# Four conditioned transformer layers on eight cores: table openings, split first loads, value banks and dummy matmuls

### What does this kernel compute?

```python
# x: (2, 1024, 256) float32, cond: (2, 256)
x = L0(x, cond)  # HGRN: gated linear scan with ternary weights, then a gated ternary MLP
x = L1(x, ...)   # dense attention (16 heads of 16) and a dense GELU MLP
x = L2(x, ...)   # the same with ternary weights and activations rounded to 8 bits
x = L3(x, ...)   # dense attention with one head of 256, then a dense GELU MLP
# layers 1 and 2:
qkv = (h @ Wqkv + bqkv).reshape(B, L, 3, H, HD)
attn = softmax(einsum('blhd,bmhd->bhlm', q, k) * HD ** -0.5)
out = einsum('bhlm,bmhd->blhd', attn, v).reshape(B, L, D)
x = x + gate * (out @ Wproj + bproj)
x = x + gate2 * (gelu(h2 @ W1 + b1) @ W2 + b2)
```

### What does the change do?

Four things. ScalarE's program opens with an activation of one column, in the function that it uses first, in eleven stage functions (`attention` had such an opening before). In `attention_rows` the two chunks' values get PSUM banks of their own, their bias is added by GpSimd in `attention` as it copies them, ScalarE reads the second chunk's values, and the first queries and two of the six last key loads are issued from ScalarE's queue. Eight dummy matmuls stand behind the first turn of a stage and sixteen at the end of a stage, in the places shown. The ten at the end of `attention_rows` wait for the last low halves and write to another bank.

```diff
+def open_table(nc, m, act, func):
+    m.act_chain.link(act, nc.scalar.activation(m.opened[:, :], m.ones[:, 0:1], func))
+WARM_TURNED, WARM_STAGE_END = 8, 16
# opened with Abs: hgrn_gates; with Exp: attention (as before), wide_attention;
# with Copy: hgrn_scan, ternary_mlp, attention_rows, projection, dense_mlp,
# wide_rows, own_projection, own_mlp
+            open_table(nc, m, act, ACT.Copy)
...
# ternary_mlp (dense_mlp, projection and own_mlp alike; projection only if dense)
             turn_rows(0)
+            keep_warm(nc, m, 0, WARM_TURNED)
...
# end of TensorE's program in ternary_mlp, projection, dense_mlp, own_projection
+            keep_warm(nc, m, 0, WARM_STAGE_END)
...
# attention_rows
+    def value_out(c, t):
+        at = (4 + 2 * (c % 2)) * BANK + t * D
+        return m.ps[:, at:at + D]
...
             write_pair(1, 0)
-            stacks.load_first_queries(sp, 0)
             write_pair(1, 1)
             sp.wait_ge(*qk_out[0].upto(64))
-            stacks.load_first_keys(sp, 1)
+            stacks.load_first_keys(sp, 1, range(4))
...
-            for c in range(CH):
+            for c in range(CH - 1):
                 v_outputs(c)
...
# end of ScalarE's program
+            act.wait_ge(*qk_out[0].upto(32))
+            stacks.load_first_queries(act, 0)
+            act.wait_ge(*stacks.preset.upto(2))
+            act.wait_ge(*qk_out[0].upto(64))
+            stacks.load_first_keys(act, 1, (4, 5))
+            c = CH - 1
+            for t in range(CT):
+                act.wait_ge(*v_mm.upto(2 * c + t // 2 + 1))
+                nc.scalar.activation(m.v[:, c * CT + t, :], value_out(c, t), ACT.Copy,
+                                     scale=1.0 if dense else dq[:, c % 2, t:t + 1]).then_inc(v_ready.sem, 1)
...
# TensorE, v_products
-                if c:
-                    pe.wait_ge(*v_ready.upto(CT * c))
+                if c and not dense:
+                    pe.wait_ge(*dq_ready.upto(c + 1))
...
             turn(0)
-            if dense:
-                keep_warm(nc, m, 0, 8)
+            keep_warm(nc, m, 0, WARM_TURNED)
...
-            keep_warm(nc, m, 6, WARM_ROWS)
+            pe.wait_ge(*qk_low.upto(4 * CH))
+            keep_warm(nc, m, 0, WARM_ROWS)
...
# attention, GpSimd
-                    ins = pool.tensor_copy(v_st[:, i % 2, t, :, 0:HD], v[...])
+                    ins = pool.tensor_tensor(v_st[:, i % 2, t, :, 0:HD], v[...], m.srow[:, part]..., ALU.add)
```

More of the change, by code:

```diff
@@ L1180, in later_reads @@
                     later.read_row(act, j, fill_bank(("row", j)))
+            open_table(nc, m, act, ACT.Abs)
             rest.magnitudes(act)
@@ L2195, in attention_rows @@
     w = [m.w[:, a:a + n].rearrange("p (k n) -> p k n", k=KD) for a in ((at, QKV_LOW_AT[1]) if dense else (at,))]
-    vb = m.srow[:, 0:D]
     c0 = COLS[f"L{layer}_qk"][0]
     qk_bias = [m.cols[:, c0 + i:c0 + i + 1] for i in range(4)]
+    def value_out(c, t):
+        at = (4 + 2 * (c % 2)) * BANK + t * D
+        return m.ps[:, at:at + D]
     with nc.Block() as block:
@@ L2276, in v_outputs @@
                 p = c % 2
-                if c == 0:
-                    dve.wait_ge(*rows_in.upto(ROW_LOADS))
                 for t in range(CT):
                     dve.wait_ge(*v_mm.upto(2 * c + t // 2 + 1))
-                    psv = m.ps[:, 4 * BANK + t * D:4 * BANK + (t + 1) * D]
+                    psv = value_out(c, t)
                     if dense:
-                        ins = nc.vector.tensor_tensor(m.v[:, c * CT + t, :], psv, vb, ALU.add)
+                        ins = nc.vector.tensor_copy(m.v[:, c * CT + t, :], psv)
                     else:
-                        ins = nc.vector.scalar_tensor_tensor(m.v[:, c * CT + t, :], psv, dq[:, p, t:t + 1], vb, ALU.mult, ALU.add)
+                        ins = nc.vector.tensor_scalar(m.v[:, c * CT + t, :], psv, dq[:, p, t:t + 1], None, ALU.mult)
                     ins.then_inc(v_ready.sem, 1)
@@ L2393, in v_products @@
                         pairs = [(high[:, p, k, toks], w[0][:, k, cols]) for k in range(KD)]
-                    mm = split_products(nc, m.ps[:, 4 * BANK + t * D:4 * BANK + (t + 1) * D], pairs)
+                    mm = split_products(nc, value_out(c, t), pairs)
                     if t % 2:
@@ L2467, in load, with load_first_keys, load_first_queries @@
         self._keys(sp, i % STACKS, hg, slice(0, L), cols, self.arrived[i % STACKS])
-    def load_first_keys(self, sp, c):
+    def load_first_keys(self, eng, c, parts=range(6)):
         cols = slice(c * HALF, (c + 1) * HALF)
-        self._keys(sp, 0, place(0)[1], cols, cols, self.first_in)
-    def load_first_queries(self, sp, c):
+        self._keys(eng, 0, place(0)[1], cols, cols, self.first_in, parts)
+    def load_first_queries(self, eng, c):
         cols = slice(c * HALF, (c + 1) * HALF)
-        self._queries(sp, 0, place(0)[1], cols, cols, self.arrived[0] if c else self.first_in)
+        self._queries(eng, 0, place(0)[1], cols, cols, self.arrived[0] if c else self.first_in)
     def _rows(self, half, blk, hg, odd, cols):
@@ L2487, in _queries, with _keys @@
                 sp.dma_start(self.q[at:at + HD, s, :, to], self._rows(half, 0, hg, odd, cols)).then_inc(arrived.sem, 16)
-    def _keys(self, sp, s, hg, to, cols, arrived):
-        for odd in range(2):
-            for r, half in enumerate((0, 1, 0)):
+    def _keys(self, sp, s, hg, to, cols, arrived, parts=range(6)):
+        for part in parts:
+            odd, r = divmod(part, 3)
+            for half in ((0, 1, 0)[r],):
                 at = HALF_ROWS * odd + r * HD
@@ L2510, in attention @@
     w_high, = S("w_high")
-    pair_mm, pair_read, qk_out1 = S("pair_mm", "pair_read", "qk_out1")
+    pair_mm, pair_read, qk_out1, rows_in = S("pair_mm", "pair_read", "qk_out1", "rows_in")
     negated, = S("negated")
@@ L2633, in _ @@
             pool.wait_ge(*ones_set.upto(2))
+            pool.wait_ge(*rows_in.upto(0))
             for i in range(NG):
@@ L2645, in _ @@
                 for t in range(TB):
-                    ins = pool.tensor_copy(v_st[:, i % 2, t, :, 0:HD],
-                                           v[:, b * TB + t, hg * HG * HD:(hg + 1) * HG * HD].rearrange("p (j d) -> p j d", j=HG))
+                    part = slice(hg * HG * HD, (hg + 1) * HG * HD)
+                    ins = pool.tensor_tensor(v_st[:, i % 2, t, :, 0:HD], v[:, b * TB + t, part].rearrange("p (j d) -> p j d", j=HG),
+                                             m.srow[:, part].rearrange("p (j d) -> p j d", j=HG), ALU.add)
                     if t < TB - 1:
@@ L2876, in high_piece @@
                 nc.scalar.activation(m.w[:, at:at + n], raw_weights(m)[:, at:at + n], ACT.Copy).then_inc(w_high.sem, 1)
-            m.act_chain.link(act, nc.scalar.activation(max_t[:, 0, 0:1], m.ones[:, 0:1], ACT.Exp))
+            open_table(nc, m, act, ACT.Exp)
             for pair in range(FIRST_PAIRS):
@@ L3228, in _ @@
                     turn(c)
+                if c == 0:
+                    keep_warm(nc, m, 0, WARM_TURNED)
                 if c >= 2:
                     down(c - 2)
+            keep_warm(nc, m, 0, WARM_STAGE_END)
         @block.scalar
@@ L3747, in four_layers @@
         m.unshift = sb("unshift", [P, 1])
+        m.opened = sb("opened", [P, 1])
         m.w = sb("w", [P, 2 * WL_COLS], BF16)
```

### What did one profiled run look like?

One profiled execution on the slowest core, in us unless ns is written; L12 is line 12 of the kernel. 1 busy time (PEld: TensorE's weight loads), 2 busy tenths in 40 slices (PEclk: granted clock), 3 DMA queues, 4 the chain that ended last, 5 costly groups with the idle time before them and its releaser, 6 DMA issues. The chain is left out here.

```text
span 924.7 us, 16310 instructions; the slowest of 8 cores (912.2 to 924.7 us)
## 1 busy us (share of the span) xinstructions
PE 675.4 (73%) x5017; PEld 320.2 (35%) x5017; DVE 658.7 (71%) x1373; ACT 537.8 (58%) x674; POOL 257.0 (28%) x246
## 2 busy tenths in 40 slices
PE   1234574245778999999975896799999998476875
PEld 0112332122544333333333384333333333244544
DVE  3576766876775899999616458599999952787622
ACT  4867864125934388777871632347777786254432
POOL 1121336345643004000002644310540000354433
PEclk9997677557988799999996997999999999768898
DMA  8994000012025101000002202510100000221000
GB/s 250 332 321 164 21 1 1 0 54 95 1 80 134 35 2 36 2 2 2 2 2 44 104 1 74 149 36 2 36 2 2 2 2 1 47 102 41 1 1 12
DMA packets 18467, 50.75 MB, mean 55 GB/s; under 512 B 3904, under 2 KB 10957, under 8 KB 15950
## 3 DMA queue, kind: packets, MB, share of 16 engines
q1 hardware_dynamic: 18376, 49.70, 17.5%
q10 hardware_dynamic: 8, 0.00, 0.0%
HBM read 45.16 MB, written 4.47 MB: 54 GB/s over the span
## 5 line engine op out<-in xcount | busy, mean ns | idle before, releaser
L2852 ACT ACTIVATE arena<-ps 128x1024 f32<-128x1024 f32 x256 | 247.8, 1023 | 76.2 <-PE ps L2714 75.7
L2800 DVE TENSOR_REDUCE arena<-ps 128x1 f32<-128x512 f32 x448 | 275.8, 682 | 12.5 <-PE ps L2684 10.8
L2730 PE MATMUL ps<-arena 128*32 128x256 f32 x2048 | 159.3, 391 | 3.6 <-ACT arena L2852 1.4
L2684 PE MATMUL ps<-arena 48*128 48x512 bf16 x480 | 152.3, 387 | 3.9 <-DVE arena L2797 2.4
L2714 PE MATMUL ps<-arena 49*128 49x512 bf16 x512 | 115.8, 383 | 4.7 <-ACT arena L2852 4.1
L2684 PEld LDWEIGHTS ps<-arena 48*128 48x128 bf16 x480 | 40.8, 93 | 129.8 <-issue 126.5
L2012 POOL TENSOR_TENSOR arena<-arena,neghalf 128x4 f32<-128x4 f32 (+1 forms) x12 | 16.9, 1407 | 244.7 <-DVE arena L1975 109.7
L2146 PE MATMUL ps<-arena,w 128*128 128x512 bf16 (+1 forms) x244 | 58.7, 403 | 14.6 <-DVE arena L2138 12.8
L2730 PEld LDWEIGHTS ps<-arena 128*32 128x32 f32 x2048 | 43.5, 108 | 69.6 <-issue 64.2
L2646 POOL COPY arena<-arena 128x64 f32<-128x64 f32 x64 | 11.6, 237 | 162.4 <-PE ps L2730 162.2
L1401 PE MATMUL ps<-ident,arena 128*128 128x128 f32 x108 | 20.3, 347 | 49.6 <-DVE arena L1297 18.1
(11 more groups left out here) (396 smaller groups left out, 1200.6 us busy)
## 6 DMA issues: line engine op xcount, KB each, us to landing
arena<-in_ada_w SPq DMA_DIRECT2D x6, 1536.0 KB, 22.3
arena<-in_w SPq DMA_DIRECT2D x7, 1024.0 KB, 11.6
arena<-qk SPq DMA_DIRECT2D x72, 64.0 KB, 2.2
qk<-arena SPq DMA_DIRECT2D x16, 256.0 KB, 2.5
arena<-in_cond_w SPq DMA_DIRECT2D x1, 3584.0 KB, 14.1
arena<-in_w SPq DMA_DIRECT2D x3, 768.0 KB, 8.8
arena<-in_w SPq DMA_DIRECT2D x1, 2048.0 KB, 24.4
arena<-in_ada_w SPq DMA_DIRECT2D x1, 1792.0 KB, 10.2
```

The lines of the kernel that those rows point to most:

```text
L2684: return nc.tensor.matmul(m.ps[:, bank:bank + BANK], q_st[rows, s, j // 2, q * P:(q + 1) * P], k_st[rows, s, j // 2, half * BANK:(half + 1 ...
L2730: mm = nc.tensor.matmul(m.ps[32 * j:32 * j + 32, PV_BANK + cols.start:PV_BANK + cols.stop], v_st[:, h // 2 % 2, t, j, :], prob[:, step % S ...
L2800: nc.vector.tensor_reduce(maxes[:, h % 2, col, half:half + 1], m.ps[:, bank:bank + BANK], AX.X, ALU.max).then_inc(maxed.sem, 1)
L2852: nc.scalar.activation(prob[:, step % SLOTS, 2 * r:2 * r + 2, :].rearrange("p j n -> p (j n)"), m.ps[:, (2 + 2 * r) * BANK:(4 + 2 * r) * B ...
```

### How fast was the old version?

| | |
|---|---|
| time, median of 3 runs | 929.15 us (928.34 to 929.25) |
| profiled execution: its time, span of the slowest core | 926.23 us, 924.7 us (core 7) |
| spans of the other cores | 912.2 to 923.2 us |
| TensorE busy | 675.4 us, 73% |
| VectorE busy | 658.7 us, 71% |
| ScalarE busy | 537.8 us, 58% |
| GpSimd busy | 257.0 us, 28% |
| mean granted TensorE clock, core 7 | 0.883 |

### Did it help?

New time over old: 0.9919, so faster.

| | before | after |
|---|---|---|
| time, median of 4 runs | 928.75 us (926.19 to 929.25) | 920.72 us (920.11 to 921.47) |
| ratio, 95% interval | | 0.9919 [0.9899, 0.9940] |
| profiled execution: its time, slowest core's span | 926.23 us, 924.7 us | 921.02 us, 919.4 us |
| mean granted clock (share of full speed), cores 0 to 7 | 0.866 to 0.892 | 0.899 to 0.915 |

The kernel is 8.0 us (0.8%) faster. The costliest groups of the page of after: fifteen table loads, one at the start of each stage, stand on the opening's line (they answer to the earlier trace rows), and the dummies are now 283 matmuls.

What follows compares the result with a forecast made beforehand. It took each stage's first serial chain (transposes, ScalarE's read, VectorE's low half) to set the time where the change acts. 11 + 5 - 1.5 + 2 = 16.5 us, cut to 14.5 us, gave 914.5 us, range 907 to 923.

Steps and rivals of the forecast that it cites:

- stages bound later by something else: Pipelines bound later by VectorE or a DMA return some of the 16.5 us sum, leaving 14.5 us.
- 1.05 us in nine or ten stages: Stage starts: ScalarE's first read moves from about 2.65 to 1.6 us behind the barrier; about 11 us with two short stages.
- this chain sets the time whatever the busy shares say: Where the change acts in a stage: transposes, ScalarE's read and VectorE's low half, ahead of the first product, set the time.
- The step on the clock: Stage ends and starts: dummies fill idle stretches and raise the clock, 0.7 us in seven stages, 5 us.
- less 1.5 us for the eight dummies behind the first turn: Behind first turns: eight dummies cost nothing at full clock, up to 1 us where it is low; minus 1.5 us.
- The 0.23 us for a product at full clock: Stage whose first transfer is issued at 500.85: full-clock time claimed per product, put down to [rows 1].
- 0.32 us: Same stage: time of each of 18 products, which together took 5.81 us.
- the 8.18 us of idle time ahead: Idle stretch ahead of the turn at 501.04, which dummies at stage ends were to fill; clock given as 0.50 there.
- The rival of the prediction: Low-clock dummies delay first products in eight stages and ScalarE's transfer issues hold value reads: about 932 us; slower 0.05.
- The row stage, 2 us: Two row stages: loads moved to ScalarE's queue and values not waiting for eviction give 1 us each, 2 us.
- The other half of the rival: Row stages: ScalarE's transfer issues hold its last value reads; part of the slower case, about 932 us, chance 0.05.

### Why the prediction had the direction and forecast too much

The time was forecast at 914.5 us, in a range of 907 to 923 us, and came out at 920.72 us: 8.0 us were gained where the forecast had 14.5 us. The forecast added up 11 us for table loads that a one-column activation (the "opening") starts at a stage's barrier, 3.5 us for dummy matmuls that were to raise TensorE's clock, and 2 us for the row stages, and took 2 us off for stages bound later by something else. The main cause of the gain is the set of table loads taken off the first chain of a stage (3.4 us when they were the only edit, ratio 0.9963 [0.9946, 0.9981]). With the openings and the new row stage together, and no new dummies, the kernel was at 921.65 us (0.9940 [0.9919, 0.9962], 5.6 us). The dummies alone gave 2.3 us (0.9975 [0.9956, 0.9994]); what they add in the changed kernel is not shown, since its interval [0.9899, 0.9940] overlaps the one without them. The main cause of the shortfall is that the 11 us of the openings were three times what was measured, and that attention, for which the sum had nothing, became longer by about 4 us.

**The step that missed: "1.05 us in nine or ten stages", 11 us for the openings.** What happens at one opening was read rightly: the load now runs from the barrier on, and from the start of the turn (TensorE's transposes) to ScalarE's read of it the second projection needs 0.73 us in place of 2.00 us. The cost of an opening was read rightly too: the loads took 1283 ns in the mean of the fifteen, and the column came right behind its load (500.60 us for 1.28 us, then the column at 501.89 us for 0.20 us). That this reaches the stage's end was assumed, by the sentence that this chain sets the time whatever the busy shares say. With the openings as the only edit it did reach it in the second projection (-1.10 us), the wide attention (-1.12 us) and the first row stage (-0.98 us), and in part in the first projection (-0.69 us). It did not in the scan (57.03 and 57.02 us), in the second row stage (+0.15 us), in the wide row stage (-0.19 us), or in the last stage (+0.05 us). All stages but the two of attention were 4.4 us shorter in the mean over cores, where 11 us were booked. In the wide row stage the trace of both kernels names the next wait. Before:

```profile
848.41 2.46 DVE L3338 SCALAR_TENSOR_TENSOR fin<-X,own_flags,fin 128x512 f32<-128x512 f32 x3
849.13 1.28 ACT L2132 ACT_TABLE_LOAD   x1 [6.79 <-PE ps L1401]
850.43 1.09 ACT L2132 ACTIVATE arena<-ps 128x512 bf16<-128x512 f32 x2
851.13 1.29 DVE L2138 TENSOR_TENSOR arena<-ps,arena 128x512 bf16<-128x512 f32 x2 [0.25 <-ACT arena L2132]
```

After:

```profile
845.82 2.46 DVE L3371 SCALAR_TENSOR_TENSOR fin<-X,own_flags,fin 128x512 f32<-128x512 f32 x3
...
846.83 1.08 ACT L2143 ACTIVATE arena<-ps 128x512 bf16<-128x512 f32 x2
848.45 1.29 DVE L2149 TENSOR_TENSOR arena<-ps,arena 128x512 bf16<-128x512 f32 x2 [0.17 <-DVE fin L3371]
```

The stage's first turn starts at 847.97 us before and at 845.37 us after. The read comes 1.0 us earlier in the stage, 1.46 us behind the turn in place of 2.46 us. But VectorE takes the low half only when it is done with its own rows (`fin`): it had 0.25 us of idle time ahead of it before and still 0.17 us after, so the low half starts 3.08 us behind the turn in place of 3.16 us.

The last stage shows a second way to lose it. With the openings alone it stayed at 16.95 us, against 16.90 us: its first products come 2.85 us behind the turn's start in place of 3.42 us, but its mean granted clock was 0.77, no higher than before (0.78 and 0.79 in the two executions), and 0.50 in its first 6 us. The kernels in which it became shorter are those that have the dummies.

**The step on the clock: 0.7 us in each of seven stages, less 1.5 us for the eight dummies behind the first turn.** Its net of 3.5 us against 2.3 us measured (0.6 to 4.1 us by the interval) is fair, but that is luck in part, for the stages and the roles were wrong. The 0.23 us for a product at full clock, set against 0.32 us, stands in none of the rows that it was put down to. The trace of before shows it, and the 1.9 us for eight, in the dummies of the same shape at the end of the first row stage and at the start of attention (core 7; the timeline, then the two windows, with a granted clock of 1.00):

```profile
287.64 2.32 PE L159 MATMUL ps<-ones 128*128 128x512 bf16 x10
290.31 1.89 PE L159 MATMUL ps<-ones 128*128 128x512 bf16 x8 [0.34 <-PEq L2199]
```

```profile
287.64:289.96 2.32, 2.32 (x12) 0.88 (x9) 0.75 (x2) 0.00 (x0) 0.00 (x0) 1.00 0.25 58
290.31:292.20 1.89, 1.89 (x10) 0.75 (x12) 0.43 (x1) 1.45 (x2) 0.00 (x0) 1.00 0.24 56
```

The 0.32 us is of a stretch with a mean clock of 0.69 (505.64 to 511.45 us), not of 0.50; and the 0.50 is that of the turn and the wait behind it, while the 8.18 us of idle time ahead (492.86 to 501.04 us) had 0.67. The sixteen at the stage's end did fill part of that idle time, which is 4.73 us in the changed kernel, but on core 7 the turn behind them ran at 0.50 as before and took the same 1.94 us. The 0.7 us in seven stages was the author's estimate: with the dummies alone two stages became about 2 us shorter (-2.26 and -1.95 us), the first row stage 0.49 us, and the dense MLP and the second row stage 0.76 and 0.95 us longer.

The eight cost nothing where the clock was full: in the last stage the first product comes 2.84 us behind the turn's start with them and 2.85 us without. Where it was 0.50 they cost more than the 1 us allowed: on core 7 the first product of the dense MLP comes 5.15 us behind the turn's start in the changed kernel and 3.59 us without the new dummies. The gain is in two stages, the first projection (-2.26 us with the dummies alone) and the last stage (-1.95 us), and the eight that were booked as a cost are needed for it. Without them, the sixteen at stage ends kept, the projection was back at 19.5 us from 17.8 us, and the last stage at 16.9 us from 14.6 us; the kernel took 923.26 us (0.9969 [0.9938, 1.0001]). For the projection this is the weaker finding: with no new dummies at all it took 19.0 us in the mean, and 17.8 us on two of eight cores. In the last stage TensorE turned at a granted clock of 1.00 (0.63 us), then idled 2.22 us for the low half, and its 24 products took 5.28 us at a granted clock of 0.51; with the eight in this wait they took 2.78 us at 1.00. Whether the eight would do it without the sixteen was not tried.

The rival of the prediction, dummies at the low clock ahead of the first products, did happen. Start of the first ternary MLP, TensorE on core 7, before and then after; the granted clock from the turn to the first product is 0.50 in both:

```profile
200.01 1.94 PE L1789 MATMUL ps<-ident,arena 128*128 128x128 f32 x8 [9.69 <-PEq L1232]
...
203.70 4.42 PE L1815 MATMUL ps<-w,arena 128*128 128x512 bf16 x10 [1.75 <-ACT arena L1848]
```

```profile
200.41 1.94 PE L1797 MATMUL ps<-ident,arena 128*128 128x128 f32 x8 [9.70 <-PEq L1238]
...
202.14 3.62 PE L159 MATMUL ps<-ones 128*128 128x512 bf16 x8
...
205.55 2.31 PE L1823 MATMUL ps<-w,arena 128*128 128x512 bf16 x8
```

The eight took 3.62 us, and the first product comes 5.14 us behind the turn's start, where it was 3.69 us before and 2.78 us on most cores with the openings and no new dummies. The opening's gain is more than eaten there: the stage took 62.4 us before and 62.1 us after, but 60.4 us without the new dummies. The dense MLP of layer 1 went the same way, 1.4 us longer with them and 0.3 us without. Against the changed kernel without the new dummies, these two MLPs are together 2.9 us longer, and the first projection and the last stage 3.3 us shorter.

**The row stage, 2 us.** With the new row stage and the bias on GpSimd as the only edits the row stages were 1.5 and 2.0 us shorter, more than the 1 us each of the sum, and yet the kernel was at 0.9987 [0.9964, 1.0010] of before, no difference that can be told. Attention was longer by 2.8 and 1.2 us in that kernel. The other half of the rival, transfer issues that hold ScalarE's last value reads, can be seen but stayed small: on core 7 of the changed kernel the reads start at 286.60 us, behind two issues from 285.67 us on, and end 0.4 us behind SyncE's last issue. GpSimd had room for the bias: in the first attention stage on core 7 it was busy for 24.97 us of 194.87 us, before the change for 21.79 us of 190.88 us.

**What the sum did not have: attention's opening.** An attention stage took 186.8 to 187.6 us where the granted clock was 1.00 throughout, and up to 195 us where it fell to 0.50 for a while in the first 55 us; behind them the mean clock was 1.00 in each kernel. Over the 64 cores profiled in eight executions the length and the mean clock of the first attention stage have a correlation of -0.96 (clock taken to two decimals). First loads that land later are not the reason there: with the new row stage alone the first product behind the opening dummies started 1.82 us into the stage on all eight cores, as on 15 of 16 in the kernel before. In the kernel before, 15 of 32 attention stages came through in under 188 us, with the openings alone 5 of 16. With the new row stage or the new dummies ahead it was 2 of 80. The means went up by 2.1 and 2.2 us in the changed kernel, together 4.3 us, against 9.7 us that all other stages gained; but the second attention stage differs by 1.6 us between the two executions of the kernel before alone. Why the low clock is met more often is open: the records show that the stage's length goes with the clock, not which property of the stage ahead brings the clock down. Taking out the new dummies did not bring 187 us back (191.5 and 189.4 us).

The same core is not steady either: core 3 had a first attention stage of 187.02 us in one execution of the kernel before and of 192.12 us in another. No run here shows what it varies with.

### What carries over to other kernels?

A one-column activation at the start of a stage was cheap here (0.20 us) and took the table load of 1.28 us out of the first wait: in the second projection the read came 0.73 us behind the turn's start in place of 2.00 us. Before multiplying its gain by the number of stages, look in each for the wait that ends next, and for whether its products run at the low clock. Try dummy matmuls in the wait between the turn and the first product of a stage whose turn runs at full clock: in the last stage eight of them took 1.89 us, moved the first product by nothing, and the 24 products behind took 2.78 us at a granted clock of 1.00 in place of 5.28 us at 0.51. In the first ternary MLP, at a granted clock of 0.50, eight took 3.62 us, and the first product came 5.14 us behind the turn's start on core 7 in place of 2.78 us on most cores, so try them stage by stage. Where long stages change length with the granted clock, as attention did here (186.8 us at 1.00, 195.1 us at 0.93), take several cores and more than one execution before a stage's gain or loss is believed.

### What did the runs show of the hardware that was not expected?

- In the last stage without the eight dummies TensorE turned its rows in 0.63 us at a granted clock of 1.00 and was then idle for 2.22 us; the next 24 products took 5.28 us at a granted clock of 0.51. With eight dummies in that wait they took 2.78 us at 1.00.
- Eight cores that run one program in one execution differ by 5 us in one stage of 190 us, and the length goes with the granted clock (186.97 us at 1.00, 192.12 us at 0.96).
- A stage's gain can be lost in the next stage: with the row stages 1.5 and 2.0 us shorter, attention was 2.8 and 1.2 us longer, at a mean granted clock of 0.95 and 0.97 in place of 0.98 and 0.99.
